# Grouped attention: the values product in high and low parts, placed behind the next block's scores

## What was changed

The product of probabilities and values becomes a `split_product` (three `float32r` products) instead of one `float32` product, so `v` and `probT` get a high part, which ScalarE copies, and a low part, which VectorE subtracts (`v_low`, `prob_low`). The product moves from the end of a block's step to behind the scores of the next step. ScalarE's copy of its result (`copy_o`) goes ahead of the next step's exponentials. `prob_low` stands on VectorE between the second and the third instruction of `turn`, and `v_low` behind it. The addition to x (`add`) is of the block two steps back and stands ahead of the normalisation. The mask is inverted in place (`hidden = mask`), to free the room.

```diff
-        hidden = k.sb(ctx, "a1_hidden", [P, NB, P], I32)
+        hidden = mask
...
-        v = k.sb(ctx, "a1_v", [P, NB, HD])
+        v = k.sb(ctx, "a1_v", [P, 2, NB, HD], F32R)
...
-        probT = k.sb(ctx, "a1_probT", [P, 2, R * P])
+        probT = k.sb(ctx, "a1_probT", [P, 2, 2, R * P], F32R)
...
                 last.then_inc(S["s_ready"], 1)
+                if before(g, b):
+                    attend(*before(g, b))
                 if b < 4:
                     unit(g, 1, b)
...
+            def attend(g, b):
+
+                t = 8 * g + b
                 pe.wait_ge(S["pt_copied"], t + 1)
                 pe.wait_ge(S["v_copied"], t + 1)
                 if before(g, b):
                     pe.wait_ge(S["low_ready"], NB + t)
-                nc.tensor.matmul(ps[:, OT_BANK, :], v[:, b, :], probT[:, b % 2, :], start=True, stop=True)\
+                split_product(nc, ps[:, OT_BANK, :], parts(v, b), [probT[:, b % 2, part, :] for part in (HI, LO)])\
                   .then_inc(S["ot_ready"], 1)
...
             group(G - 1, last=True)
+            attend(G - 1, NB - 1)
             output(G - 1, NB - 1, range(R))
...
-                nc.scalar.copy(v[:, b, :], ps[:, V_BANK, 0:HD]).then_inc(S["v_copied"], 1)
+                nc.scalar.copy(v[:, HI, b, :], ps[:, V_BANK, 0:HD]).then_inc(S["v_high"], 1)
...
+                if before(g, b):
+                    copy_o(*before(g, b))
                 act.wait_ge(S["bias_ready"], t + 1)
...
                 act.wait_ge(S["pt_ready"], t + 1)
-                after_first(act, S["ot_ready"], t - 1)
-                nc.scalar.copy(probT[:, slot, :], ps[:, PT_BANK, :]).then_inc(S["pt_copied"], 1)
+                nc.scalar.copy(probT[:, slot, HI, :], ps[:, PT_BANK, :]).then_inc(S["pt_high"], 1)
+
+            def copy_o(g, b):
+                t = 8 * g + b
                 act.wait_ge(S["ot_ready"], t + 1)
...
                 nc.vector.tensor_tensor(turned[:, slot, 0, :], bank, cos[:, tok], ALU.mult)
                 nc.vector.tensor_tensor(turned[0:hot, slot, 1, :], bank[hot:P, :], sin[hot:P, tok], ALU.mult)
+                if low:
+                    prob_low(*low)
                 nc.vector.tensor_tensor(turned[hot:P, slot, 1, :], bank[0:hot, :], sin[0:hot, tok], ALU.mult)\
                   .then_inc(S["turned"], 1)
+
+            def prob_low(g, b):
+                t = 8 * g + b
+                dve.wait_ge(S["pt_high"], t + 1)
+                low_part(nc.vector, probT[:, b % 2, LO, :], ps[:, PT_BANK, :], probT[:, b % 2, HI, :])\
+                  .then_inc(S["pt_copied"], 1)
+
+            def v_low(g, b):
+                dve.wait_ge(S["v_high"], 8 * g + b + 1)
+                low_part(nc.vector, v[:, LO, b, :], ps[:, V_BANK, 0:HD], v[:, HI, b, :]).then_inc(S["v_copied"], 1)
...
                 if before(g, b):
                     o_low(*before(g, b))
+                    if before(*before(g, b)):
+                        add(*before(*before(g, b)), last if b >= 2 else None)
                 dve.wait_ge(S["exp_ready"], R * (t + 1))
...
                 if project or b < 4:
-                    turn(next_g, half, h)
-                if before(g, b):
-                    add(*before(g, b), last if b else None)
+                    turn(next_g, half, h, low=(g, b))
+                else:
+                    prob_low(g, b)
+                if b < 4:
+                    v_low(g, b + 4)
+                elif project:
+                    v_low(g + 1, b - 4)
```

More of the change, by code:

```diff
@@ L807, in grouped_attention @@
             "pt_ready", "pt_copied", "ot_ready", "ot_copied", "y_ready", "y_added",
-            "split", "low_ready")}
+            "split", "low_ready", "v_high", "pt_high")}
         block = ctx.enter_context(nc.Block())
@@ L1034, in step @@
                 act.wait_ge(S["pt_ready"], t + 1)
-                after_first(act, S["ot_ready"], t - 1)
-                nc.scalar.copy(probT[:, slot, :], ps[:, PT_BANK, :]).then_inc(S["pt_copied"], 1)
+                nc.scalar.copy(probT[:, slot, HI, :], ps[:, PT_BANK, :]).then_inc(S["pt_high"], 1)
+            def copy_o(g, b):
+                t = 8 * g + b
                 act.wait_ge(S["ot_ready"], t + 1)
                 after_first(act, S["y_ready"], t - 1)
-                nc.scalar.copy(oT[:, slot, HI, :], ps[:, OT_BANK, :]).then_inc(S["ot_copied"], 1)
+                nc.scalar.copy(oT[:, b % 2, HI, :], ps[:, OT_BANK, :]).then_inc(S["ot_copied"], 1)
             for b in range(NB):
@@ L1055, in _ @@
             group(G - 1, last=True)
+            copy_o(G - 1, NB - 1)
         @block.vector
@@ L1076, in _, with turn @@
             OWN = 3
-            def turn(g, half, h):
+            def turn(g, half, h, low=None):
                 r = 10 * g + rotation(half, h)
@@ L1141, in _ @@
                     turn(0, 0, b - 5)
+                if b >= 5:
+                    v_low(0, b - 5)
             x_low(NB - 1)
             turn(0, 0, R - 1)
+            v_low(0, R - 1)
             k.arrived(dve, "a1_mask")
@@ L1152, in _ @@
             group(0)
-            with dve.Fori(1, G - 1) as g:
+            group(1)
+            with dve.Fori(2, G - 1) as g:
                 group(g)
@@ L1158, in _ @@
             o_low(G - 1, NB - 1)
+            add(G - 1, NB - 2, stats)
             add(G - 1, NB - 1, stats)
```

## The computation

```python
q = (query @ Wq).reshape(nb, q_len, 32, 128).transpose(0, 2, 1, 3)
k = (key @ Wk).reshape(nb, q_len, 8, 128).transpose(0, 2, 1, 3)
v = (value @ Wv).reshape(nb, q_len, 8, 128).transpose(0, 2, 1, 3)
q = q * cos + _rotate_half(q) * sin
k = k * cos + _rotate_half(k) * sin
k = jnp.repeat(k, 4, axis=1)
v = jnp.repeat(v, 4, axis=1)
scores = jnp.einsum('bhqd,bhkd->bhqk', q, k) / jnp.sqrt(jnp.float32(128))
scores = jnp.where(mask == 0, jnp.float32(-1000000000.0), scores)
attn = jax.nn.softmax(scores, axis=-1)
x = jnp.einsum('bhqk,bhkd->bhqd', attn, v)
x = x.transpose(0, 2, 1, 3).reshape(nb, q_len, 32 * 128)
return x @ Wo
```

## Baseline

| what | number |
|---|---|
| median time, lowest to highest | 1342.5 us, 1342.42 to 1348.09 |
| profiled execution: its own time, its span | 1345.19 us, 1343.1 us |
| busy over the span: PE, DVE, ACT, POOL | 1206.5, 907.5, 418.9, 492.9 us |
| stretch 280 to 820 us (540 us): PE, DVE, ACT, POOL busy | 536.37, 384.71, 162.74, 223.86 us |
| granted TensorE clock in that stretch | 1.00 |
| L986, product with the values, 2 instructions each, x128 | 65.4 us, mean 592 ns |
| L44, L45, L46, output product, x256 each | 112.5, 101.3, 102.3 us |
| L868, POOL, rotation's addition of a query head, x64 | 81.4 us, mean 1273 ns |
| L1036, ACT, copy of the transposed probabilities, x64 | 37.5 us, mean 586 ns |
| L56, DVE, low part of the attended values 128x512, x55 in 290 to 823 us | 37.5 us, mean 682 ns |

### Its profile

How to read it: one execution, slowest core, us unless ns; L and a number is a source line. 1 busy time by engine, 2 the same in 40 slices (tenths; PEclk the granted TensorE clock), 3 DMA queues, 4 the chain that set the end, 5 groups by cost and what they waited for, 6 DMA issues and landing times. The chain is left out here.

```text
span 1343.1 us, 17473 instructions
## 1 busy us (share of the span) xinstructions
PE 1206.5 (90%) x5812; PEld 863.3 (64%) x5812; DVE 907.5 (68%) x1580; ACT 418.9 (31%) x1120; POOL 492.9 (37%) x477
## 2 busy tenths in 40 slices
PE   6889598899999999999999999768999699788776
PEld 5766454677777777777777777546888455345433
DVE  5597855777767777676767777546455589576775
ACT  4432111133323223323323233344321344204443
POOL 4382244544344443444343442112112034443431
PEclk9979899999999999999999999879999899897888
DMA  6000330110101111110101000042000300000001
GB/s 229 1 1 1 112 132 27 44 32 25 40 25 32 30 31 31 31 31 23 39 23 39 23 16 1 1 153 100 0 1 1 121 1 1 0 1 1 0 1 63
DMA packets 22553, 49.24 MB, mean 37 GB/s; under 512 B 4257, under 2 KB 5282, under 8 KB 20962
## 3 DMA queue, kind: packets, MB, share of 16 engines
q1 hardware_dynamic: 22498, 48.53, 11.0%
HBM read 46.42 MB, written 2.10 MB: 36 GB/s over the span
## 5 line engine op out<-in xcount | busy, mean ns | idle before, releaser
L868 POOL TENSOR_TENSOR a_qT<-a_turned 128x512 f32<-128x512 f32 x64 | 81.4, 1273 | 271.6 <-DVE a_turned L1088 271.6
L1027 ACT ACTIVATE a_prob<-ps,a_bias 128x128 f32<-128x128 f32 x256 | 90.5, 366 | 174.5 <-DVE a_bias L1117 174.5
L44 PE MATMUL ps<-a_xT,a_wq 128*128 128x512 f32 x288 | 125.8, 437 | 0.2 <-DVE a_xT L56 0.2
L44 PE MATMUL ps<-a_wo,a_oT 128*128 (+1 forms) x256 | 112.5, 440 | 10.7 <-DVE a_oT L56 10.7
L1110 DVE COPY_PREDICATED ps<-a_hidden,a_fill 128x512 f32<-128x512 int32 x64 | 71.7, 1120 | 65.9 <-issue 65.3
L46 PE MATMUL ps<-a_xT,a_wq 128*128 128x512 f32 x288 | 115.0, 399 | 0.0
L45 PE MATMUL ps<-a_xT,a_wq 128*128 128x512 f32 x288 | 114.7, 398 | 0.0
L46 PE MATMUL ps<-a_wo,a_oT 128*128 (+1 forms) x256 | 102.3, 400 | 0.0
L45 PE MATMUL ps<-a_wo,a_oT 128*128 (+1 forms) x256 | 101.3, 396 | 0.0
L968 PEld LDWEIGHTS ps<-a_kT,a_qT 128*128 128x128 f32 x512 | 66.3, 192 | 41.3 <-issue 38.6
L127 POOL TENSOR_SCALAR varpe<-meanvar 128x1 f32<-128x1 f32 x64 | 21.0, 329 | 191.1 <-DVE meanvar L122 191.1
(11 more groups left out here) (317 smaller groups left out, 2918.3 us busy)
## 6 DMA issues: line engine op xcount, KB each, us to landing
a_piece<-in_a_wq SPq DMA_DIRECT2D x32, 256.0 KB, 2.6
a_piece<-in_a_wo SPq DMA_DIRECT2D x32, 256.0 KB, 3.0
f_whole<-in_f_w SPq DMA_DIRECT2D x6, 1024.0 KB, 6.1
ctxT<-in_ctxT SPq DMA_DIRECT2D x4, 1024.0 KB, 8.0
x<-in_x SPq DMA_DIRECT2D x8, 256.0 KB, 8.7
f_w<-in_f_w SPq DMA_DIRECT2D x2, 1024.0 KB, 7.2
a_wk<-in_a_wk SPq DMA_DIRECT2D x8, 256.0 KB, 2.7
a_wv<-in_a_wv SPq DMA_DIRECT2D x1, 2048.0 KB, 13.3
```

What stands on the lines that cost most here:

```text
L44: nc.tensor.matmul(out, weights[HI], moving[HI], start=first, stop=False)
L868: nc.gpsimd.tensor_tensor(dst, turned[:, slot, 0, :], turned[:, slot, 1, :], ALU.add)\
L1027: nc.scalar.activation(prob[:, slot, h, :], ps[:, S_BANK, h * P:(h + 1) * P], ACT.Exp, bias=bias[:, slot, h:h + 1], scale=scale, accum_out ...
```

## Expected

TensorE, busy 536 of 540 us in grouped attention, was taken to set the pace. Late rotation +24.5 us, cheaper products -7 and last steps -3 summed to +14.5 us: 1358 us predicted, range 1348 to 1370.

## Timing with the edit

The edit cost 1.8% of the run time.

The changed kernel takes 1369.84 us (median of six, 1366.58 to 1371.93) against 1346.27 us for the kernel before in the same comparison; the ratio is 1.0179, with a 95% interval of 1.0157 to 1.0201. It is slower by 24 us. The profiled execution took 1370.92 us, with a span of 1369.0 us.

A forecast was written before the change was run, and what follows sets the result against it.

The forecast's parts named there:

- That the rotation would be late, and by how much: Last step of each half: third rotation product waits for copy and subtraction, scores start 1.6 us later, 15 times, +24.5 us.
- What a wait costs: Scores awaiting the last head's rotation: only the 1.6 us delay counted, 15 times, +24.5 us; TensorE taken at full granted clock.
- The saving of three float32r products over one float32 product: Values product on TensorE: 0.70 us instead of 0.86, saving 0.16 us in each of 45 other projecting steps, -7 us.
- The last steps without projection: Last four steps, paced by a chain through all engines: values product leaves that chain, -3 us.
- That VectorE's added work fits into its idle time: VectorE in the attention: two added subtractions, 0.9 us a step, otherwise fit its idle time (385 of 540 us busy).
- The way to the other side: Last head's rotation still in time through an earlier copy: only savings stay, 1330 us; faster by over 0.5% given 0.08.

## Review

### Why the prediction had the right cause and too small a size

**The main cause of the outcome** is the place of one subtraction on VectorE. The subtraction that forms the low part of the probabilities, `prob_low`, was put in front of the last rotation product, and it waits for ScalarE's copy of probabilities that TensorE has just transposed. The rotation of the last of four heads is late by that, and twice in every eight token blocks the scores of a block wait for it 2.14 us with TensorE idle. Put behind the rotation product, with everything else of the change kept, it takes the kernel from 1.0179 times the time before (1369.84 us) to 0.992 times (1335.97 us).

**That the rotation would be late, and by how much: right.** The forecast was 1.6 us later in 15 places, 24.5 us in all; with the savings taken off it came to 14.5 us more than 1342.5, which is 1357 us, where 1358 was stated. The distance from one block's scores to the next block's over this wait grew from 9.03 to 10.80 us, 1.77 us each in the 14 places counted. The chain ran as foreseen: ScalarE's copy, VectorE's subtraction, the third rotation product, GpSimd's addition, TensorE's scores. This delay, with 24.8 us over 14 places, is the larger part of the loss. With the subtraction moved behind the third product the distance was 9.58 us, so 1.22 of the 1.77 us belong to its place alone. The other 0.55 us stayed, and they go with VectorE's mask: in these steps it took 0.81 us on average in the kernel before and 1.36 us with the subtraction moved. The prediction had no such term.

**What a wait costs: too small, and this is the step that failed.** The prediction counted the wait as its own length only, with TensorE otherwise at full clock. In 10 of 14 steps behind the wait the granted clock fell to its lower level for part of the step, and such a step took 13.65 instead of 12.03 us. That is 10 times 1.6, 16 us, and 1.3 us more in the last group, where the step behind the wait took 9.02 us against 7.71 with the subtraction moved. With nine otherwise useless products that kept TensorE busy through the wait, the scores came as late as before (10.75 us from scores to scores), the clock stayed at 1.00, and the kernel took 1351.47 us: 18 us less than the changed one, with more work. With this term the forecast sum of 14.5 us would have been 32, near the 29.9 us that the attention lost in the profiled execution from its first scores to its last.

**The saving of three float32r products over one float32 product: right, and a little more came.** Foreseen was 0.16 us a step. The steps behind the wait at full clock fell from 12.19 to 12.03 us, by just that; the ordinary ones from 8.78 to 8.50, by 0.28. The rest is in the steps with b = 1, which took 9.05 us on average before and 8.50 after: in the kernel before the mask took 1.71 us in six of the seven and 0.69 to 1.01 us in the steps of 8.66 us, and in one of the six, looked at closely, the output product and the transposes, which need results of VectorE, started 0.2 and 0.4 us later than in the step behind it. In the changed kernel the values product stands ahead of them. With the product left in float32 and only the order changed they took 8.65 us, so that part is the order's. "FP8 and Floating Point Precision" of the Trainium skill (section "TensorE Precision Notes") counts four passes for a true float32 product. The rows agree nearly: 0.86 us for one of 128x512, 3.7 times the 0.23 us of a float32r one.

**The last steps without projection: right in kind.** Foreseen were 3 us less in four steps, because the values product leaves the chain through all engines. Three steps took 25.2 us before and 22.9 with the subtraction moved, and 22.9 also with only the order changed and the product left in float32, so it is the place of the product and not its price. In the changed kernel they took 24.3, for one of them ran into the low clock.

**That VectorE's added work fits into its idle time: right, nearly.** The kernel with the subtraction moved does all of it and is 0.8% faster than the kernel before; its wait for the rotation is 13.1 us in sum, against 9.2 us with the same order and no low parts.

**The way to the other side** that was named, the rotation in time and only the savings left, with 1330 us, is what the moved subtraction came close to: 1335.97 us, with a wait of 13.1 us in all in 14 places still there. It got there by another way than the copy coming earlier.

**What stays open.** From its first scores to its last the attention of the profiled executions grew by 29.9 us, and the whole span by 25.9. The first scores came 2.6 us later in the changed kernel (5.2 us later with the subtraction moved), and what follows the last scores in the attention took 0.6 us less. The stages behind it, where nothing was changed, took 464.3 us in the kernel before and 458.3 in the changed one, and 460.4, 458.6 and 456.9 us with the subtraction moved, with TensorE kept busy, and with the order alone. The largest single difference is in the token attention near the end, where the clock is low in other stretches. That some 4 to 7 us come back there in all four kernels may be the clock or something that the four share, such as the inverted mask in place; no run separates this. It also means that of the gain of 0.8% with the subtraction moved only 4.7 us in 59 steps (563.4 against 568.1 us) are shown to be the attention's. The clock falls behind 11 of 15 nearly equal waits; why not behind the other four, no run shows.

### What to carry to other kernels

When work is put on an engine that is not the bottleneck, idle time in sum is not enough: look which of its results the busy engine waits for last, and put new work that itself has to wait behind that result, never between its parts. A wait of TensorE in a stretch without idle time costs more than its length where the clock falls behind it; here a wait of 2.14 us cost another 1.6 us behind it in most places, and waits up to 1.2 us only themselves. And where two engines slow each other, look at which of their instructions meet, for the order decides that too: with the subtraction moved, the steps in front of the awaited scores took 8.7 to 9.1 us where the mask took 0.7 to 0.8 us, and 9.7 to 9.8 us where it took 1.4 to 1.6 us.

### What the runs showed of the hardware

Waits of 2.06 to 2.15 us in otherwise unbroken work lowered TensorE's granted clock to 1.2 GHz in 11 of 15 places and not in the other four, where the wait was 2.14 us too; filling them with products prevented this in all 15. At the lower level the product runs at half rate: starts of float32r products are 0.43 us apart and not 0.23.

VectorE's mask of 128x512, which reads two tiles of SBUF, and GpSimd's large operations take turns. These lines are from the kernel with the subtraction moved:

```profile
444.24 0.69 DVE L1133 COPY_PREDICATED ps<-a_mask,a_fill 128x512 f32<-128x512 int32 x1 [0.77 <-issue]
...
444.39 1.69 POOL L56 TENSOR_TENSOR a_wq<-a_piece,a_wq 128x512 fp32r<-128x512 f32 x1
...
453.04 1.28 POOL L56 TENSOR_TENSOR a_wq<-a_piece,a_wq 128x512 fp32r<-128x512 f32 x1
...
453.29 1.58 DVE L1133 COPY_PREDICATED ps<-a_mask,a_fill 128x512 f32<-128x512 int32 x1 [1.35 <-issue]
```

In the first pair the mask starts 0.15 us ahead, takes 0.69 us, and GpSimd's operation takes 1.69 us. In the second GpSimd starts 0.25 us ahead and takes 1.28 us, and the mask takes 1.58 us. So it is in the attention of all five profiled kernels: a mask that starts first or alone takes 0.69 to 0.70 us, and one that starts behind a GpSimd operation takes longer by what was left of that operation, less 0.12 to 0.15 us. In the kernel before, GpSimd's splits (L56) took 1.26 to 1.31 us when they started first and 1.61 to 1.78 us when the mask did. The three products of the rotation, which read PSUM and one tile of SBUF, took 0.68 to 0.69 us each time. The mask's mean rose from 1.12 to 1.50 us with the change, since it now starts behind a GpSimd operation in 60 of 63 steps found in the trace, and did so in 43 of 64. "GPSIMD Engine Reference" of the Trainium skill (section "1. Specifications") says that the two share their interfaces to SBUF and contend when VectorE reads two inputs from it. The rows are in line with that, but no run here took GpSimd away to show it.
